# Reordering the first weight loads and moving the exponential's table load in a three-block transformer kernel

### What does this kernel compute?

```python
x   = x + cross_attention(layernorm(x), ctx)   # one head of 512, 8192 keys, 512 queries
x   = x + linear_attention(layernorm(x))       # 16 heads, relu(q), relu(k)
out = x + moe_and_conv(layernorm(x))           # 4 experts, 4-tap convolution

# cross attention (q: 512 x 512, k = v = ctx: 8192 x 512)
qp = q @ Wq.T + bq;  kp = k @ Wk.T + bk;  vp = v @ Wv.T + bv
attn = softmax(qp @ kp.T / sqrt(32))
y = (attn @ vp) @ Wo.T + bo
```

### What does the change do?

Chunk 0 of both weights is loaded and split in two halves of 256 columns, with the first products of the fold on these halves. Chunk 1 of the output weight is split by ScalarE and VectorE, not by GpSimd, and GpSimd takes the cast of chunk 0 of the query weight instead. The loads, the splits and the places of x's transposes are reordered. The warming products use a broadcast column of ones, seven of them and not ten. A one-column exponential is issued at step 8 of the tile loop.

```diff
-WARM = 10
+WARM = 7
@@ sync
-            load_weights(0)
-            load_x(0)
-            load_weights(1)
-            load_x(1)
-            load_x(2)
-            load_weights(2)
-            load_x(3)
-            load_weights(3)
+            load_wv0(0)
+            load_wo0(0)
+            load_wo0(1)
+            load_wv0(1)
+            load_wv(1)
+            load_wo(1)
+            load_wo(2)
+            load_x(0)
+            load_wv(2)
+            load_x(1)
+            load_wo(3)
+            load_wv(3)
+            load_x(2)
+            load_x(3)
@@ gpsimd
+            pool.memset(ones[:], 1.0).then_inc(ones_ready, 1)
             pool.memset(ident[:], 0.0).then_inc(ident_ready, 1)
...
-            pool.memset(ones[:], 1.0).then_inc(ones_ready, 1)
-            for e in range(1, C):
+            for e in range(2, C):
                 split_wo(e)
+            pool.wait_ge(wq_loaded[0], 16)
+            pool.tensor_copy(wq[0][:, 0, :], wq_raw[:, 0, :]).then_inc(wq0_high, 1)
@@ scalar
-            high_wv(0)
-            act.wait_ge(wo_loaded[0], 16)
-            act.copy(wo[0][:, 0, :], wo_raw[:, 0, :]).then_inc(wo0_high, 1)
+            high_wv0(0)
+            high_wo0(0)
+            high_wo0(1)
+            high_wv0(1)
             high_wv(1)
+            act.wait_ge(wo_loaded[1], 16)
+            act.copy(wo[0][:, 1, :], wo_raw[:, 1, :]).then_inc(wo1_high, 1)
             std_of(0)
+            high_wv(2)
             apply_of(0)
             std_of(1)
-            high_wv(2)
+            high_wv(3)
             apply_of(1)
+            high_xT(0, XT_BANKS)
             std_of(2)
-            high_xT(0, XT_BANKS)
             apply_of(2)
-            high_wv(3)
+            high_xT(1, XT_BANKS)
             std_of(3)
-            high_xT(1, XT_BANKS)
             apply_of(3)
-            high_wq(0)
@@ scalar, the tile loop
+                if s == 8:
+                    act.activation(exp_table[:], ones[:], ACT.Exp)
                 if 0 <= k + LEAD < TILES:
                     exponents(k + LEAD)
@@ vector
-            low_wv(0)
-            dve.wait_ge(wo0_high, 1)
-            dve.tensor_tensor(wo[1][:, 0, :], wo_raw[:, 0, :], wo[0][:, 0, :].bitcast(F32), ALU.subtract).then_inc(wo0_ready, 1)
+            low_wv0(0)
+            low_wo0(0)
+            low_wo0(1)
+            low_wv0(1)
             low_wv(1)
+            dve.wait_ge(wo1_high, 1)
+            dve.tensor_tensor(wo[1][:, 1, :], wo_raw[:, 1, :], wo[0][:, 1, :].bitcast(F32), ALU.subtract).then_inc(wo1_ready, 1)
             first_stats(0)
             ln_scale(0)
+            low_wv(2)
             first_stats(1)
             ln_scale(1)
-            low_wv(2)
+            low_wv(3)
             first_stats(2)
             ln_scale(2)
+            first_stats(3)
             low_xT(0, XT_BANKS)
-            first_stats(3)
-            low_wv(3)
             ln_scale(3)
@@ tensor
-            pe.wait_ge(ident_ready, 2)
-
             def warm(products):
+                some = ones[:].to_broadcast([P, P])
                 for n in range(products):
-                    pe.matmul(bank[:, 7, 0:P], ident[:], ident[:], start=True, stop=True)
+                    pe.matmul(bank[:, 3, 0:P], some, some, start=True, stop=True)
+
+            pe.wait_ge(ones_ready, 1)
...
-            transposed_at = {(1, 2): 0, (2, 0): 1, (2, 2): 2, (3, 1): 3}
-            for e in range(C):
-                pe.wait_ge(wv_ready, e + 1)
-                if e == 0:
-                    pe.wait_ge(wo0_ready, 1)
+            def first_part(c, h, k):
+
+                a = wv[(0, 1, 0)[k]][:, 0, c * P:(c + 1) * P]
+                b = wo[(0, 0, 1)[k]][:, 0, h * HALF:(h + 1) * HALF]
+                pe.matmul(bank[:, WVO_BANKS[c], h * HALF:(h + 1) * HALF], a, b, start=(h == 0 and k == 0),
+                          stop=False)
+
+            for h in range(2):
+                if h == 0:
+                    pe.wait_ge(wv0_high, 1)
+                pe.wait_ge(wo0_high, h + 1)
+                for k in range(3):
+                    if k == 1 and h == 0:
+                        pe.wait_ge(wv0_ready, 1)
+                    if k == 2:
+                        pe.wait_ge(wo0_ready, h + 1)
+                    for c in range(2):
+                        first_part(c, h, k)
+            pe.wait_ge(wv0_ready, 2)
+            for c in range(2, C):
+                fold_part(0, c)
+
+            transposed_at = {(2, 1): 0, (2, 3): 1, (3, 1): 2, (3, 3): 3}
+            for e in range(1, C):
+                pe.wait_ge(wv_ready, e)
+                if e == 1:
+                    pe.wait_ge(wo1_ready, 1)
                 else:
-                    pe.wait_ge(wo_ready, e)
+                    pe.wait_ge(wo_ready, e - 1)
                 for c in range(C):
                     fold_part(e, c)
                     if (e, c) in transposed_at:
+                        if transposed_at[e, c] == 0:
+                            pe.wait_ge(ident_ready, 2)
                         transpose_x(transposed_at[e, c])
```

More of the change, by code:

```diff
@@ L92, in perceiver_block @@
         root_table = sb("root_table", [P, 1])
+        exp_table = sb("exp_table", [P, 1])
         arena = sb("arena", [P, ARENA * 256])
@@ L223, in perceiver_block @@
         piece_ready = sem("piece_ready")
+        wq0_high = sem("wq0_high")
         wq_high = sem("wq_high")
@@ L229, in perceiver_block @@
         wv_ready = sem("wv_ready")
+        wv0_loaded = [sem(f"wv0_loaded{h}") for h in range(2)]
+        wo0_loaded = [sem(f"wo0_loaded{h}") for h in range(2)]
+        wv0_high = sem("wv0_high")
+        wv0_ready = sem("wv0_ready")
         wo0_high = sem("wo0_high")
         wo0_ready = sem("wo0_ready")
+        wo1_high = sem("wo1_high")
+        wo1_ready = sem("wo1_ready")
         wo_high = sem("wo_high")
@@ L359, in _, with load_wv, load_wo, load_wo0 @@
         def _(sp):
-            def load_weights(e):
+            def load_wv(e):
                 sp.dma_start(wv_raw[:, e, :], wv_in[e]).then_inc(wv_loaded[e], 16)
+            def load_wo(e):
                 sp.dma_start(wo_raw[:, e, :], wo_t[e]).then_inc(wo_loaded[e], 16)
+            def load_wv0(h):
+                part = slice(h * HALF, (h + 1) * HALF)
+                sp.dma_start(wv_raw[:, 0, part], wv_in[0][:, part]).then_inc(wv0_loaded[h], 16)
+            def load_wo0(h):
+                part = slice(h * HALF, (h + 1) * HALF)
+                sp.dma_start(wo_raw[:, 0, part], wo_t[0][:, part]).then_inc(wo0_loaded[h], 16)
             def load_x(t):
                 sp.dma_start(xs[:, t, :], x[t]).then_inc(x_loaded[t], 16)
-            load_weights(0)
+            load_wv0(0)
[5 more added lines that the diff above has]
+            load_wo(2)
             load_x(0)
-            load_weights(1)
+            load_wv(2)
             load_x(1)
+            load_wo(3)
+            load_wv(3)
             load_x(2)
-            load_weights(2)
             load_x(3)
-            load_weights(3)
             for e in range(C):
@@ L426, in split_wo @@
                 pool.tensor_copy(wo[0][:, e, :], wo_raw[:, e, :]).then_inc(wo_high, 1)
-                pool.wait_ge(wo_high, e)
+                pool.wait_ge(wo_high, e - 1)
                 pool.tensor_tensor(wo[1][:, e, :], wo_raw[:, e, :], wo[0][:, e, :].bitcast(F32), ALU.subtract).then_inc(wo_ready, 1)
-            pool.memset(ones[:], 1.0).then_inc(ones_ready, 1)
-            for e in range(1, C):
+            for e in range(2, C):
                 split_wo(e)
+            pool.wait_ge(wq_loaded[0], 16)
+            pool.tensor_copy(wq[0][:, 0, :], wq_raw[:, 0, :]).then_inc(wq0_high, 1)
             for e in range(C):
-                pool.wait_ge(wq_high, e + 1)
+                if e == 0:
+                    pool.wait_ge(wq0_high, 1)
+                else:
+                    pool.wait_ge(wq_high, e)
                 pool.tensor_tensor(wq[1][:, e, :], wq_raw[:, e, :], wq[0][:, e, :].bitcast(F32), ALU.subtract).then_inc(wq_ready, 1)
@@ L444, in _ @@
             pool.tensor_tensor(wr[:, :, 1, :], wr_raw, wr[:, :, 0, :].bitcast(F32), ALU.subtract).then_inc(wr_ready, 1)
-            pool.wait_ge(wv_ready, C)
+            pool.wait_ge(wv_ready, C - 1)
             pool.wait_ge(ctl_ready, 2)
@@ L450, in _ @@
                 if e == 0:
-                    pool.wait_ge(wo_loaded[0], 16)
+                    pool.wait_ge(wo0_loaded[0], 16)
+                    pool.wait_ge(wo0_loaded[1], 16)
                 else:
@@ L606, in _, with high_wv0, high_wo0 @@
             act.activation(root_table[:], ones[:], ACT.Sqrt)
-            high_wv(0)
-            act.wait_ge(wo_loaded[0], 16)
-            act.copy(wo[0][:, 0, :], wo_raw[:, 0, :]).then_inc(wo0_high, 1)
+            def high_wv0(h):
+                part = slice(h * HALF, (h + 1) * HALF)
+                act.wait_ge(wv0_loaded[h], 16)
+                act.copy(wv[0][:, 0, part], wv_raw[:, 0, part]).then_inc(wv0_high, 1)
+            def high_wo0(h):
```

(45 more changed lines are left out.)

### What did one profiled run look like?

The page is one execution under the profiler, slowest core; times in us unless marked ns, Lnnn a source line. Parts: engine busy times, 40 slices in busy tenths (PEclk is TensorE's granted clock), DMA queues, the critical chain, the costliest instruction groups (busy, mean ns, idle before and its releaser), DMA issues.

```text
span 543.1 us, 6839 instructions
## 1 busy us (share of the span) xinstructions
PE 535.8 (99%) x2498; PEld 444.2 (82%) x2498; DVE 347.3 (64%) x564; ACT 255.6 (47%) x416; POOL 200.6 (37%) x132
## 2 busy tenths in 40 slices
PE   8999999999999999999999999999999999999997
PEld 7788888788888888888888888888887888888886
DVE  5574455685566866566799654799665327638757
ACT  4743334764544544444545444557356452561210
POOL 4625050323111322243145522447336959800000
PEclk9999999999999999999999999999999999999999
DMA  8711222242322223423222221243420314200002
GB/s 313 289 53 58 84 103 91 79 154 78 141 93 77 78 88 145 155 79 112 91 107 78 79 78 39 77 157 116 147 86 1 111 45 127 107 1 1 0 1 77
DMA packets 14864, 51.59 MB, mean 95 GB/s; under 512 B 1776, under 2 KB 1776, under 8 KB 14192
## 3 DMA queue, kind: packets, MB, share of 16 engines
q1 hardware_dynamic: 14832, 51.16, 26.3%
HBM read 50.11 MB, written 1.05 MB: 94 GB/s over the span
## 4 chain that ended last, share of the span: by engine, by line
PE 93%; ACT 1%; POOL 1%; issue 1%; DVE 1%; DMA 1%; SPq 0%; DVEq 0%; POOLq 0%
PE bank L1241 26%; PE bank L1322 11%; PE bank L1324 11%; PE bank L1323 11%; PE bank L1311 10%; PE bank L1313 10%; PE bank L1312 10%; PE bank L1231 1%; POOL w_v_l L485 1%; DMA wo_raw<-wo_t 1%; PE bank L1469 1%; PE bank L1478 0%; PE bank L1350 0%; PE bank L1597 0%; PE bank L1431 0%
## 5 line engine op out<-in xcount | busy, mean ns | idle before, releaser
L499 POOL TENSOR_TENSOR cn_l<-raw_n,cn_h 128x1024 fp32r<-128x1024 f32 x32 | 80.1, 2502 | 201.8 <-ACT cn_h L645 201.8
L932 DVE TENSOR_TENSOR top<-top,bank 128x512 f32<-128x512 f32 x60 | 41.3, 688 | 98.6 <-ACT ring L663 98.4
L1311 PE MATMUL bank<-qk_h,ct_h 128*128 128x512 f32 x256 | 100.5, 393 | 1.1 <-DVE top L932 1.1
L1322 PE MATMUL bank<-ph,cn_h 128*128 128x512 f32 x256 | 100.3, 392 | 0.0
L1313 PE MATMUL bank<-qk_h,ct_l 128*128 128x512 f32 x256 | 99.7, 390 | 0.0
L1324 PE MATMUL bank<-ph,cn_l 128*128 128x512 f32 x256 | 99.7, 389 | 0.0
L1323 PE MATMUL bank<-pl,cn_h 128*128 128x512 f32 x256 | 99.6, 389 | 0.0
L1312 PE MATMUL bank<-qk_l,ct_h 128*128 128x512 f32 x256 | 99.6, 389 | 0.0
L663 ACT COPY ring<-bank 128x512 f32<-128x512 f32 x64 | 37.6, 587 | 73.3 <-PE bank L1313 73.3
L670 ACT ACTIVATE ph<-ring 128x512 fp32r<-128x512 f32 x64 | 40.5, 633 | 66.2 <-PE bank L1324 44.5
L962 DVE TENSOR_TENSOR ring<-ring,shift_b 128x512 f32<-128x512 f32 x64 | 62.6, 983 | 1.9 <-ACT shift_b L681 1.9
(11 more groups left out here) (219 smaller groups left out, 863.0 us busy)
## 6 DMA issues: line engine op xcount, KB each, us to landing
raw_t<-ctx_t SPq DMA_DIRECT2D x32, 512.0 KB, 4.1
raw_n<-ctx_n SPq DMA_DIRECT2D x32, 512.0 KB, 3.3
piece_raw<-pieces SPq DMA_DIRECT2D x12, 512.0 KB, 3.2
wv_raw<-wv_in SPq DMA_DIRECT2D x4, 256.0 KB, 4.6
wo_raw<-wo_t SPq DMA_DIRECT2D x4, 256.0 KB, 4.9
xs<-x SPq DMA_DIRECT2D x4, 256.0 KB, 4.8
wq_raw<-wq_t SPq DMA_DIRECT2D x4, 256.0 KB, 5.9
wk_raw<-wk_in SPq DMA_DIRECT2D x1, 1024.0 KB, 7.6
```

Source lines behind the costliest of these rows:

```text
L499: pool.tensor_tensor(cn[p % CNB][1][:], raw_n[p % 2][:], cn[p % CNB][0][:].bitcast(F32), ALU.subtract).then_inc(cnl_ready, 1)
L932: dve.tensor_tensor(top[n % 2][:], top[n % 2][:], bank[:, S_BANKS[i % 2], :], ALU.max).then_inc(max_done, 1)
L1311: pe.matmul(bank[:, dst, :], ct[i // 2 % 2][0][:, c, keys], qk[0][:, c, :], start=(c == 0), stop=False)
L1322: pe.matmul(bank[:, c, :], keys[0][:, q % 2, d], ph[q % PB][:], start=first, stop=False)
```

### What were the times without the change?

| | |
|---|---|
| median of 3 runs | 545.12 us (544.13 to 545.36) |
| the profiled execution | 544.86 us, span 543.1 us |
| TensorE busy | 535.8 us (99%) |
| VectorE, ScalarE, GpSimd busy | 347.3, 255.6, 200.6 us |
| chain that ended last | TensorE 93% |
| first product of the fold | starts at 5.82 us |
| TensorE busy from 20 to 60 us | 40.0 of 40.0 us |

### What did the forecast say?

The prediction took TensorE as almost all of the chain of waits from about 20 us on. It summed 0.4 us at the fold and 1.2 us at the exponential to 1.6 us, giving 543.5 us, range 542.5 to 544.7.

### What happened to the run time?

The kernel needs nearly the same time, 0.19% less.

| | before | changed |
|---|---|---|
| median of 20 runs | 544.89 us | 543.85 us |
| ratio | | 0.9981 (95%: 0.9975 to 0.9988) |
| profiled execution | 544.86 us | 543.54 us |
| its span | 543.1 us | 541.7 us |

The changed kernel is 1.04 us faster by the medians, 0.19%. One of the twenty executions of the changed kernel took 3091.95 us; the ratio is of the others.

What follows compares the result with a forecast made beforehand.

Steps and rivals of the forecast that it cites:

- the table load: Before the first exponential: moving the 1.28 us load to tile 8 removes most score-tile waits, 1.1 us idle, about 1.2 with refill.
- the first place: The fold of the weights: chunk 1 starts about 1.7 us earlier, much is given back, query projection at about 19.6, 0.4 us gained.
- the start of chunk 1 of the fold at 7.85 us: In the fold: a cast and a subtraction on faster engines end near 7.7 to 8.0, after chunk 1 of wv landed by 6.28.
- the forecast's 11.8: Chunk 1 to query projection: 8.4 us of old stretch plus about 1.4 of products, then 2.0 us behind the last transpose.
- the bare transpose: End of the fold: x's last transpose now stands last, so its cast and subtraction, hidden before, leave 2.0 us before the projection.
- The saving travels: From about 20 us on: a microsecond saved at the fold's end or between score tiles should reach the kernel's end.

### Why was the prediction right, and which sizes were off?

The forecast was 1.6 us faster, 543.5 us; measured were 1.04 us, 543.85 us, inside the range. The direction and the mechanism of the table load were right. The gain forecast at the first place, the fold of the two weights, was not there, so that the time fell well inside the range is in part luck.

- **Main cause.** The gain is the exponential's table load, taken out of the way of the first exponential. With a one-column exponential at step 8 alone, in the otherwise old kernel, the ratio was 0.9982 (0.9974 to 0.9991); with the whole change 0.9981. In all traces with that exponential and nothing else changed behind the fold, 517.52 to 517.58 us pass from the first product of the query projection to the first store, in the two without it 518.47 and 518.53: 0.95 us more.
- **The table load, forecast at 1.2 us.** This term was too large by 0.25 us. It counted both waits of TensorE (0.40 and 0.68 us) as the load's and 0.1 us for starting again behind them; one wait of 0.45 us stays with the load moved, as it belongs to the score loop. That loop goes from ScalarE's copy to VectorE's maximum and subtraction, to the exponential, to VectorE's sum and to the second exponential in the same bank, and takes 3.67 us for a step, while TensorE needs about 2.76 (twelve products at 0.23 us from start to start). With the first of VectorE's sums cut to 8 columns, the step took 3.15 us and that wait was gone too. The trace before showed the loop's period already, 3.68 us in the distance of the two waits (102.43 to 106.11). A second error went the other way: a wait costs more than its row states, as TensorE's products overlap when none waits (0.39 us long, 0.23 from start to start). From one start to the next it was 0.79 and 1.07 us at the two waits and is 0.84 us at the one that stays, which makes 0.79 us of the 0.95 us gained, where the stated waits alone make 0.63.
- **The table load's price on ScalarE.** The load took 1.28 us in both places, and the exponential behind it started at once (66.95 + 1.28, then 68.24). The Trainium skill, "ScalarE: Activation LUTs", section "What ACT_TABLE_LOAD costs", gives about 1283 ns for the load, which agrees, and about 1380 ns of drain on top, which this trace does not show. The loop lost only 0.90 us of the 1.28, from maximum to maximum 3.90 us with the load and 3.00 without, because without the load the first exponential waits 0.41 us for VectorE's subtraction in the same place.
- **The fold, forecast at 0.4 us.** Measured: nothing. The changed order without that exponential had a ratio of 1.0005 (0.9996 to 1.0014). The step that failed is the start of chunk 1 of the fold at 7.85 us. It was 7.75 in the profiled execution, which was a lucky one, the shortest of twenty: four other traces with the same halved loads had 8.64, 9.00, 9.02 and 9.20, against 9.60 and 9.68 in the old order. Those four were executions slower than their medians; by an estimate from the medians and the stretches of these five traces, chunk 1 begins at 8.1 to 8.7 in a median execution. The forecast took one row of one trace (chunk 1 of the value weight landed by 6.28) as an upper bound for a shorter way to it; with halved loads its cast began between 5.62 and 7.08. It also counted one cast and one subtraction behind the landing, 1.4 to 1.7 us; ScalarE casts the two weights one after the other, and from the first cast to chunk 1 it took 2.11 to 2.17 us in all five traces.
- **What the early start is spent on.** That the last transpose of x stands bare at the end was forecast, and holds: 2.0 us lie between its start and the projection, with TensorE idle for 1.40 of them. From chunk 1 to the projection it is 11.7 to 11.9 us in the new order, as the forecast's 11.8, where it was 10.4 to 10.7. So a start that is 0.4 to 1.9 us earlier meets a stretch that is about 1.3 us longer.
- **What the forecast did not see.** It treated the bare transpose as a matter of its place. Moving it one place earlier brought 0.2 us in the trace, of the 0.69 between two places, and nothing in the time (543.83 us); TensorE then waited 0.28 us for x's layer norm. The norm's first statistics stand behind chunk 1's split on VectorE (8.02 us, 7.54 before) and its last tile is ready at 17.54 (17.61 before), so it gained next to nothing from the reordering. With x transposed without its norm, at the old places and with the splits of the transposed x put ahead of the last tile's norm, chunk 1 to projection took 10.32 us and the kernel 542.93 us, 0.9 us less than the changed one; which of the three brings how much of it is not shown.
- **The saving travels.** That TensorE is the chain behind 20 us, and hands on what is saved ahead of it, was right: 0.34 us at the projection and 0.95 behind it make the 1.29 us by which the first store came earlier in the two profiles.
- **Left open.** Whether halved transfers land later by themselves. In the first 7 us the traces with halves moved 1.36 to 1.46 MB and those with whole loads 1.64 to 1.70; the Trainium skill, "DMA: Bandwidth & Descriptors", section "Bandwidth", has efficiency rise with the size of a transfer, measured with transfers issued from GpSimd, and the traces agree in direction. Halving also puts two more issues ahead of chunk 1 in the sync engine's list (its load was issued at 2.58 us, at 1.63 with chunk 0 whole), which the runs do not part from the size. And with chunk 0 loaded whole the kernel's ratio was 0.9981 as well.

### What carries over to other kernels?

A table load in front of the first use of a function is worth moving to where its engine has slack, if that first use feeds a loop that is slower than the engine it serves; count as its price what the loop loses, and look for the loop's own period before all idle time in it is put down to the load. When an early stage is started sooner, follow every chain that must meet at its end: here the layer norm of x had been put behind the very work that was hurried. A gain in the first microseconds of a kernel should not be read from one trace, because landing times differ from execution to execution by more than the gain; see first where the profiled execution lies among the kernel's times.

### What did the runs show of the hardware?

The landing times of the first loads scatter widely between executions of the same loads. With halves, the cast that waits for chunk 1 of the value weight began at 5.62, 6.47, 6.86, 6.89 and 7.08 us in five traces, and the query projection of the four of them that transpose the normed x began between 19.65 and 20.89. The stretch from the projection to the first store, in contrast, repeated within 0.06 us over 518 us among the kernels that do not differ there. A table load of 1.28 us cost the loop behind it 0.90 us, as part of it ran while the exponential would have waited in any case.
